# Self attention with per-head row tiles fed by SBUF-to-SBUF transfers, and a merged block in the second cross attention

### What does this kernel compute?

```python
def _L0_attn_ref(x, q_weight, v_weight, out_w, out_b):
    ...
    q = jnp.einsum('tbm,mhd->tbhd', x, q_weight)
    k = jnp.einsum('tbm,mhd->tbhd', x, q_weight)
    qq = jnp.sum(q * q, axis=-1)
    kk = jnp.sum(k * k, axis=-1)
    qk = jnp.einsum('tbhd,sbhd->tsbh', q, k)
    squared_dist = qq[:, None] + kk[None, :] - 2.0 * qk
    attn_logits = -squared_dist * scale
    attn_weights = jax.nn.softmax(attn_logits, axis=1)
    A = jnp.einsum('mhd,nhd->hmn', q_weight, q_weight) * scale
    XA = jnp.einsum('tbm,hmn->tbhn', x, A)
    PXA = jnp.einsum('tsbh,sbhm->tbhm', attn_weights, XA)
    PXAV = jnp.einsum('tbhm,mhd->tbhd', PXA, v_weight).reshape(x.shape[0], x.shape[1], -1)
    return PXAV @ out_w.T + out_b
...
def _L1_xattn_ref(q, k, v, Wq, Wk, Wv, Wo):
    ...
    qh = (q @ Wq).reshape(B_, Sq, N_HEAD, D_K).transpose(0, 2, 1, 3)
    kh = (k @ Wk).reshape(B_, Sk, N_HEAD, D_K).transpose(0, 2, 1, 3)
    vh = (v @ Wv).reshape(B_, Sk, N_HEAD, D_V).transpose(0, 2, 1, 3)
    scores = jnp.einsum('bhqd,bhkd->bhqk', qh, kh) / jnp.sqrt(jnp.float32(D_K))
    attn = jax.nn.softmax(scores, axis=-1)
    ctx = jnp.einsum('bhqk,bhkd->bhqd', attn, vh)
    ctx = ctx.transpose(0, 2, 1, 3).reshape(B_, Sq, N_HEAD * D_V)
    return ctx @ Wo
...
    x = _layernorm(x + _L0_attn_ref(x, ...), axis=-1)
    x = _layernorm(x + _L0_xattn_ref(ctx_1024, ctx_1024, x, ...), axis=-1)
    x = _layernorm(x + _L0_ffn_ref(x, ...), axis=-1)
    x = _layernorm(x + _L1_attn_ref(x, ...), axis=-1)
    x = _layernorm(x + _L1_xattn_ref(x, ctx_1024, ctx_1024, ...), axis=-1)
    x = _layernorm(x + _L1_ffn_ref(x, ...), axis=-1)
```

### What does the change do?

Self attention works in chunks of four steps. x comes from DRAM already transposed; the queries of a chunk are one product of 512 columns, their squares are summed by another, and ScalarE writes both to SBUF. SyncE then distributes them with 64 transfers from SBUF to SBUF for each chunk, to the rows 32 r to 32 r + 9 of two operand tiles: 8 rows of a head each, and one row of sums of squares (the other row stays 1). The scores of a step are 32 products over 10 rows with 64 columns. The bias is added to x on GpSimd, the row statistics are formed behind each residual sum, and their transposition to the other layout is two products at the end. The context's values and the second cross attention become one block: the norm's statistics, the product of the key and query weights and the value chunks share it, the reload of the values waits for the chunks that it needs, and key tiles lie in the memory of the weights.

```diff
-def row_stats(nc, st):
...
-    plan = Steps(N, 2, 2, 3)
+    CH = 4
+    CT = CH * 128
+    C = N // CH
+    KR = HD + 2
+    plan = Steps(N, 8, 4, 8, unroll=8)
     PARTS = 8
...
+        xq = f.sb("xq", [D, 2, CT])
...
+        qT = f.sb("qT", [128, 2, CT])
+        sq = f.sb("sq", [128, CT])
+        aT = f.sb("aT", [H, 2, CT])
+        ka = f.sb("ka", [128, 2, G, CT])
+        qa = f.sb("qa", [128, 2, G, CT])
...
+        KIN = 16 * 4 * R * G
+        sums = dram["sums"]
...
-            for part, sem in ((slice(0, FIRST), first_in), (slice(FIRST, N // 2), landed), (slice(N // 2, N), landed)):
+            def chunk_in(sb, sem, c):
+                sp.dma_start(sb[:, c % 2, :], dram["xT"][:, CT * c:CT * c + CT]).then_inc(sem[c % 2], 16)
...
+            parts = [slice(8 * i, 8 * i + 8) for i in range(N // 8 - 1)] + [slice(N - 8, N - 4), slice(N - 4, N)]
+            chunk_in(xq, xq_in, 0)
+            chunk_in(xv, xv_in, 0)
+            chunk_in(xq, xq_in, 1)
+            sp.dma_start(xa[:, 0:FIRST, :], dram["x"][:, 0:FIRST, :]).then_inc(first_in, 16)
+            for c in range(C):
+                slot = c % 2
+                if c >= 2:
+                    sp.wait_ge(k_in[slot], KIN * (c // 2))
+                sp.wait_ge(q_sb, 8 * c + 8)
+                if c + 2 < C:
+                    sp.wait_ge(q_ps, 4 * c + 4)
+                    chunk_in(xq, xq_in, c + 2)
+                sp.wait_ge(a_sb, 4 * c + 4)
+                if c == 0:
+                    sp.dma_start(xa[:, FIRST:N, :], dram["x"][:, FIRST:N, :]).then_inc(landed, 16)
+                if c >= 2:
+                    sp.wait_ge(s_ps, 8 * CH * (c - 1))
+                else:
+                    sp.wait_ge(ones, 4)
+                for r in range(R):
+                    for g in range(G):
+                        q_src = qT[32 * r + HD * g:32 * r + HD * g + HD, slot, :]
+                        a_src = aT[G * r + g:G * r + g + 1, slot, :]
...
+                        sp.dma_start(ka[32 * r + HD:32 * r + HD + 1, slot, g, :], a_src).then_inc(k_in[slot], 16)
...
+            def q_rows(n, s):
+                slot = s // CH
+                act.wait_ge(q_ps, n + 12)
+                if not isinstance(n, int) or n >= 0:
+                    act.wait_ge(k_in[slot], (KIN // 8) * n + (KIN - (KIN // 2) * slot))
+                    act.wait_ge(a_ps, n + 8)
+                nc.scalar.activation(qT[:, slot, :], ps_q[:], ACT.Copy).then_inc(q_sb, 4)
+                nc.scalar.activation(sq[:], ps_q[:], ACT.Square).then_inc(q_sb, 4)
+            def a_rows(n, s):
+                slot = s // CH
+                act.wait_ge(a_ps, n + 11)
+                nc.scalar.activation(aT[:, slot, :], ps_q[0:H, :], ACT.Copy).then_inc(a_sb, 4)
             def exps(n, s):
-                done(act, s_ps, n)
+                done(act, s_ps, n, 8)
+                if not isinstance(n, int) or n >= 3:
...
+            def queries(n, s):
+                slot = s // CH
+                if not isinstance(n, int) or n >= -4:
+                    pe.wait_ge(a_sb, n + 8)
+                pe.wait_ge(xq_in[slot], 2 * n + (32 - 8 * slot))
+                nc.tensor.matmul(ps_q[:], st.w["a_wq"][:], xq[:, slot, :], start=True, stop=True).then_inc(q_ps, 4)
+            def squares(n, s):
+                pe.wait_ge(q_sb, 2 * n + 22)
+                nc.tensor.matmul(ps_q[0:H, :], st.w["a_half"][:], sq[:], start=True, stop=True).then_inc(a_ps, 4)
...
+            def scores(n, s):
+                i, slot = s % CH, s // CH
+                if i == 0:
+                    pe.wait_ge(k_in[slot], (KIN // 8) * n + (KIN - (KIN // 2) * slot))
+                done(pe, p_sb, n - 1)
+                done(pe, oT_sb, n - 4)
                 for g in range(G):
-                    last = nc.tensor.matmul(ps_q[:, g, :], st.w["a_wq3"][:, g, :], xT[:, s, :], start=True, stop=True)
-                last.then_inc(q_ps, 1)
-                done(pe, v_sb, n - 1)
-                nc.tensor.matmul(ps_v[:, 0:128], xT[:, s, :], val[:], start=True, stop=True).then_inc(v_ps, 1)
...
-                done(pe, ql_sb, n)
-                done(pe, p_sb, n - 1)
-                for g in range(G):
-                    for j in range(2):
-                        last = nc.tensor.matmul(
-                            ps_s[64 * j:64 * j + 64, g // 2, 256 * (g % 2):256 * (g % 2) + 256],
-                            ka[:, s, g, 64 * j:64 * j + 64], qb[:, s, g, :, 64 * j:64 * j + 64],
-                            start=True, stop=True)
-                last.then_inc(s_ps, 1)
+                    for r in range(R):
+                        for j in range(2):
+                            at = slice(128 * i + 64 * j, 128 * i + 64 * j + 64)
+                            last = nc.tensor.matmul(ps_s[64 * j:64 * j + 64, r, 64 * g:64 * g + 64],
+                                                    ka[32 * r:32 * r + KR, slot, g, at], qa[32 * r:32 * r + KR, slot, g, at],
+                                                    start=True, stop=True)
+                            if g == G - 1:
+                                last.then_inc(s_ps, 1)
             def attend(n, s):
                 done(pe, p_sb, n)
                 done(pe, v_sb, n)
                 done(pe, o_sb, n - 1)
-                pv = p[:, s].rearrange("p a (h t) -> p (a h) t", t=T)
...
-                done(dve, x_sb, n)
-                nc.vector.tensor_tensor(xa[:, n, :], ob[:], xa[:, n, :], ALU.add).then_inc(r_sb, 1)
+                done(dve, xb_sb, n)
+                nc.vector.tensor_tensor(xa[:, n, :], ps_out[:, 0:128], xa[:, n, :], ALU.add).then_inc(r_sb, 1)
+                done(dve, r_sb, n)
+                nc.vector.bn_stats(st.STATS[:, n, :], xa[:, n, :]).then_inc(st_sb, 1)
...
-def phase_v(nc, st, dram):
...
-                sp.wait_ge(gone[r], 16 * len(range(r, VCHUNKS, RING)))
+                sp.dma_start(dram["vo"][H * VC * m:H * (VC * m + stored(m)), :].rearrange("(k h) e -> k (h e)", h=H),
+                             vb[0:stored(m), m % RING, :]).then_inc(gone[m % RING], 16)
+            def rows_of(n, s):
+                upto = min((n * SC + SCP - 1) // VC + 1, VCHUNKS) if isinstance(n, int) else VCHUNKS
+                for r in range(RING):
+                    if len(range(r, upto, RING)):
+                        sp.wait_ge(gone[r], 16 * len(range(r, upto, RING)))
+                done(sp, y_ps, n - 4)
+                src = dram["vo"][bass.ds(n * SC * H, 128 * PC), :].rearrange("(c p) e -> p c e", p=128)
+                sp.dma_start(vo[:, s], src).then_inc(vo_in[s], 16)
+            def step(n, s):
+                if plan.has(n + 2):
+                    rows_of(n + 2, (s + 2) % 4)
+            plan.run(sp, step)
...
+            pe.wait_ge(va_sb, 2 * VCHUNKS)
+            pe.wait_ge(vd_sb, 2 * VCHUNKS)
...
-                row_stats(nc, st)
-                norm_rows(nc, st, "norm_b")
+                phase_a(nc, st, dram, second + later)
                 phase_b(nc, st, dram)
-            last = place(nc, held, st, dram, ("e_",))
+            st.EW = held.enter_context(nc.sbuf_tensor("EW", [128, 4 * H * D], F32))
+            last = [(st.EW[0:DK, :], dram["heads"])]
...
             norm_rows(nc, st, "norm_c")
             phase_c(nc, st, dram, last)
             norm_rows(nc, st, "norm_d")
             phase_d(nc, st, dram)
-            phase_v(nc, st, dram)
-            norm_rows(nc, st, "norm_e")
             phase_e(nc, st, dram)
...
```

More of the change, by code:

```diff
@@ L164, in _, with phase_a @@
             nc.scalar.activation(std[:], v[:], ACT.Sqrt).then_inc(std_ready, 1)
-def phase_a(nc, st, x, sums, later):
-    G, HG, T = 4, 4, B
+def phase_a(nc, st, dram, later):
+    G, R, T = 4, 4, B
     N = S // 2
-    plan = Steps(N, 2, 2, 3)
+    CH = 4
[3 more added lines that the diff above has]
+    plan = Steps(N, 8, 4, 8, unroll=8)
     PARTS = 8
@@ L213, in phase_a @@
+        xq_in, xv_in, k_in = (f.sems(*(f"{n}{i}" for i in range(2))) for n in ("xq_in", "xv_in", "k_in"))
         block = f.block()
-        x_h = x.rearrange("t (n j) d -> j t n d", j=2)
-        r_h = sums.rearrange("t (n j) d -> j t n d", j=2)
-        back = sums.rearrange("t p d -> p t d")
+        KIN = 16 * 4 * R * G
+        sums = dram["sums"]
         c2 = 2.0 / float(np.sqrt(HD))
@@ L234, in _, with bring @@
-            sp.wait_ge(back_in, 16 * PARTS)
+                    dst = sums[2 * part.start + j:2 * part.stop:2].rearrange("n t d -> t n d")
+                    sp.dma_start(dst, xa[64 * j:64 * j + 64, part, :]).then_inc(stored, 16)
+            def bring(i, part):
+                sp.wait_ge(stored, 32 * (i + 1))
+                rows = slice(2 * part.start, 2 * part.stop)
+                sp.dma_start(st.X[rows], sums[rows]).then_inc(back_in, 16)
+            parts = [slice(8 * i, 8 * i + 8) for i in range(N // 8 - 1)] + [slice(N - 8, N - 4), slice(N - 4, N)]
@@ new lines, in _ @@
+            chunk_in(xq, xq_in, 0)
[21 more added lines that the diff above has]
```

(138 more changed lines are left out.)

256 lines of the change are left out of this document (89 added, 167 removed).

### Where does the old version spend its time?

How to read it: one execution, slowest core, us unless ns; L and a number is a source line. 1 busy time by engine, 2 the same in 40 slices (tenths; PEclk the granted TensorE clock), 3 DMA queues, 4 the chain that set the end, 5 groups by cost and what they waited for, 6 DMA issues and landing times. The chain is left out here.

```text
span 2392.8 us, 47175 instructions
## 1 busy us (share of the span) xinstructions
PE 2090.4 (87%) x15299; PEld 1443.6 (60%) x15299; DVE 1498.9 (63%) x3032; ACT 1177.4 (49%) x2251; POOL 840.1 (35%) x742
## 2 busy tenths in 40 slices
PE   6999993899998899999998999958999999972763
PEld 5777772566666444444443774427888888861542
DVE  4666665899997355544443893324666666656575
ACT  4666661688887333333333663324555555542223
POOL 1222221566665233333333440002444444434120
PEclk9999996799999899999999999978999999995776
DMA  8121121100000331111110005742322322211002
GB/s 184 18 35 18 18 35 31 43 8 7 7 8 1 99 120 71 59 48 71 71 71 36 0 1 209 302 172 60 88 85 79 88 78 86 87 51 41 1 1 71
DMA packets 140463, 152.98 MB, mean 64 GB/s; under 512 B 6620, under 2 KB 128476, under 8 KB 130780
## 3 DMA queue, kind: packets, MB, share of 16 engines
q1 hardware_dynamic: 139820, 151.54, 20.9%
q10 hardware_dynamic: 576, 0.59, 0.1%
HBM read 103.06 MB, written 49.05 MB: 64 GB/s over the span
## 5 line engine op out<-in xcount | busy, mean ns | idle before, releaser
L1504 POOL TENSOR_TENSOR e_pn<-e_p,e_rc 128x1232 f32<-128x1232 f32 x64 | 219.3, 3427 | 229.7 <-DVE e_rc L1678 229.7
L827 POOL TENSOR_TENSOR c_gu<-c_tb,c_sg 128x512 f32<-128x512 f32 x128 | 161.8, 1264 | 331.5 <-PE c_ps_y L872 166.2
L961 ACT ACTIVATE c_sg<-c_ps_a 128x512 f32<-128x512 f32 x160 | 95.5, 597 | 239.1 <-PE c_ps_b L857 238.9
L405 DVE TENSOR_SCALAR a_qb<-a_y,w_a_mask 128x512 f32<-128x512 f32 x192 | 137.2, 767 | 109.5 <-ACT a_y L278 109.5
L1631 ACT ACTIVATE e_pT<-e_ps_t 128x512 f32<-128x512 f32 (+1 forms) x192 | 100.0, 523 | 165.5 <-PE e_ps_t L1561 165.5
L1572 PE MATMUL e_ps_y<-e_vo,e_pT 128*128 128x128 f32 x1280 | 173.8, 275 | 2.8 <-DVE X L1683 1.8
L1675 DVE TENSOR_REDUCE e_rs<-e_p 128x16 f32<-128x1232 f32 x64 | 91.9, 1436 | 134.0 <-ACT e_p L1624 134.0
L1541 PE MATMUL e_ps_k<-cT,e_g 128*128 (+1 forms) x1024 | 171.4, 301 | 5.0 <-ACT e_kk L1618 5.0
L648 ACT ACTIVATE b_pT<-b_ps_t 77x512 f32<-77x512 f32 x256 | 144.8, 590 | 61.1 <-PE b_ps_t L580 56.4
L856 PE MATMUL c_ps_a<-c_h,w_c_w 128*128 128x512 f32 x320 | 166.8, 603 | 0.0
L857 PE MATMUL c_ps_b<-c_h,w_c_w 128*128 128x512 f32 x320 | 164.3, 595 | 0.0
(11 more groups left out here) (378 smaller groups left out, 4573.6 us busy)
## 6 DMA issues: line engine op xcount, KB each, us to landing
e_vo<-vo_dram SPq DMA_DIRECT2D x64, 640.0 KB, 4.5
vo_dram<-v_vb SPq DMA_DIRECT2D x38, 1024.0 KB, 3.9
c_cb<-cb_dram SPq DMA_DIRECT2D x32, 1024.0 KB, 5.7
sums_dram<-a_xa SPq DMA_DIRECT2D x16, 256.0 KB, 3.5
X<-sums_dram SPq DMA_DIRECT2D x8, 512.0 KB, 7.6
out_dram<-X SPq DMA_DIRECT2D x8, 512.0 KB, 4.5
CTX<-ctx_dram SPq DMA_DIRECT2D x1, 2464.0 KB
b_ct<-ctxT_dram SPq DMA_DIRECT2D x32, 77.0 KB, 1.9
```

The source lines that it names most:

```text
L405: last = nc.vector.tensor_scalar(qb[:, s, :, h, :], y[:, s], st.w["a_mask"][:, h:h + 1], None, ALU.mult)
L827: nc.gpsimd.tensor_tensor(gu[:, i % GR, :], tb[:, i % 2, :], sg[:, q, :], ALU.mult).then_inc(gp_sb, 1)
L1504: nc.gpsimd.tensor_tensor(pn[:, s % 2, 0:SC, :], p[:, s % 2].rearrange("p h k -> p k h"), rc[:, s % 2].unsqueeze(1).to_broadcast([S, SC, H ...
```

### How long did it take before?

| what | before |
|---|---|
| median of 3 runs | 2393.38 us |
| the profiled execution's own time | 2394.59 us |
| span of the profile | 2392.8 us |
| TensorE products / weight loads, busy | 2090.4 us (87%) / 1443.6 us (60%) |
| VectorE / ScalarE / GpSimd, busy | 1498.9 / 1177.4 / 840.1 us |
| granted TensorE clock, mean share of full speed | 0.931 |
| TensorE busy from 200 to 300 us (self attention) | 97.06 us, clock 1.00 |
| TensorE busy from 380 to 410 us (row statistics, norm) | 0.00 us, clock 0.50 to 0.61 |
| the 64 BATCH_NORM_STATS2 of row_stats on VectorE | 15.3 us |
| TensorE busy from 410 to 420 us (phase_b begins) | 1.99 us, clock 0.50 |
| TensorE busy from 1590 to 1610 us (behind phase_v) | 0.00 us, clock 0.50 |

### Did it help?

The edit cost 16.2% of the run time.

The changed kernel takes 2782.48 us (median of 4 runs, 2780.16 to 2784.37) against 2393.2 us (4 runs): the ratio is 1.1624, with a 95% interval of 1.1604 to 1.1645. It is slower by 389 us.

A forecast was written before the change was run, and what follows sets the result against it. SyncE's issuing of 1024 transfers was taken to bound self attention, losing 97 us, with about 35 us back from the merged block: 2393 + 97 - 35, about 2455 us. Predicted 2450 us, range 2335 to 2540.

The forecast's parts named there:

- That SyncE's issuing would be the pace: Self attention: SyncE alone issues 64 transfers a chunk, 1024 in all, and so paces 16 chunks at 440 us; slower 0.74.
- The issue at 0.40 us: Self attention: each SyncE transfer estimated at 0.40 us to issue, 26 us a chunk, where TensorE needs 20.
- the 508 us that the prediction's sum gave: Self attention until the second stage's products: 440 us for 16 chunks plus about 13, 15 and 40.
- About 2 us for a chunk's other transfers and waits: Self attention: about 2 us a chunk on top of the 26 us of issues.
- The ends of the stage: Self attention: about 13 us to first operand, 15 for later weights, 40 for last chunk and way back of sums.
- 411: Kernel before: second stage begins its products at about 411 us, so the new 508 us loses 97 us.
- A step of about 4.9 us on TensorE: Self attention: a two-position step falls from 5.45 to about 4.9 us, which alone would bring 35 us.
- the 2.2 us put down: Self attention: a step's new scores, 64 records at 35 ns each, about 2.2 us against 1.95.
- The clock was named as a risk: Self attention: TensorE will pause within each chunk and its clock may fall there; no size given.
- The strongest way to the other side: Self attention: one- or eight-row transfers issue under 0.3 us, TensorE paces, time near 2315 us; faster in all 0.22.
- The merged block, 35 us back: Second cross attention: removes most of a 27.6 us TensorE standstill and 7.2 us of setup, keeps the clock up; about 35 us.
- The 7.2 us of setup behind it: Second cross attention: setup behind the 27.6 us standstill, 7.2 us, counted among what the merged block mostly removes.

### Why was the prediction wrong?

**The main cause.** The kernel became slower because one engine, SyncE, issues 1024 short transfers from SBUF to SBUF, and each holds it for 0.53 or 0.66 us: 41 us for each chunk of four steps, whose pace was 47.1 us, where the kernel before did four steps in 21.8. In the changed kernel self attention and its statistics ended 421 us later, and the merged block gave 31 us back. With half of the same transfers issued by ScalarE the kernel took 2507.36 instead of 2782.48 us, and with those of 14 of the 16 chunks left out 2527.8 us. Those 255 to 275 us are well over half of the 389 lost. With the transfers left out and the clock kept up the kernel took 2419.08 us, which with the 30 us that the merged block gives is still about 56 us above the kernel before in self attention; the transfers of the first two chunks, 42 us each, and the added products were in that run, and this rest was not taken apart.

**That SyncE's issuing would be the pace, and the kernel slower.** Right: the direction, the engine and the count of transfers. The DMA engines were 13% busy in the changed kernel (300 to 400 us) and 29% once two engines issued, so the transport had room.

**The issue at 0.40 us, 26 us in a chunk.** This is the step that failed, by its size. It was read from 64 KB loads out of DRAM, 0.43 us each, and a 16 KB store from SBUF to DRAM, 0.32 us, and carried over to transfers with both ends in SBUF, of which the kernel before has none in the rows read. Nor was 0.43 the longest issue in that trace: loads of 512 KB took 0.60 us. With the source of half of the transfers changed to DRAM, the same shapes issue in 0.47 and 0.25 us, 0.36 on average, so with that source 0.40 would have held; from SBUF the average is 0.60, and 0.64 with the gap. The difference of 0.24 us, 1024 times, is 246 us, most of the 328 by which phase_b's first product came later (836 us) than the 508 us that the prediction's sum gave.

**About 2 us for a chunk's other transfers and waits.** Too small: 47.1 - 41 is 6, which is another 57 us or so over the stage. TensorE computes the values of the next step ahead of the scores of this one, their load stood behind the chunk's 64 transfers, and SyncE waits for those scores before it fills the slot again. With that load alone moved ahead, the pace was 44.0 us and the kernel took 2731.62 us, 51 less.

**The ends of the stage: 13 us to the first operand, 15 for the later weights, 40 for the way back of the sums.** All a little short: the first transfer starts at 19 us, the later weights hold the third chunk back by about 19, and phase_b begins 54 us behind the last chunk's transfers, 24 us more together. On the other side of the difference, the kernel before begins phase_b at 415.6 us and not at 411, which makes the loss 4.6 us smaller.

**A step of about 4.9 us on TensorE, 20 us in a chunk.** Not kept over the whole loop in any run. The scores were cheaper than the 2.2 us put down, 0.91 us at full clock and 1.29 us as the kernel ran. But the clock was near half: with the transfers of the first two chunks alone a step without projections took 6.48 us, and 8.1 us a step over the whole loop. When two useless products filled the 1.18 us in which TensorE waits for VectorE in each step, the same step took 4.40 us, 6.0 us a step over the whole loop with the added products in it, and the kernel 2419.08 instead of 2527.8 us. The clock was named as a risk, without a price. In the changed kernel itself TensorE waits 14.4 to 20.9 us for each chunk (300 to 600 us), so there this cost lies behind SyncE's; and issuing half of the transfers from ScalarE took 275 us off with the clock as low as before, 0.53. The clock is most of why the kernel without the later transfers stayed slower than the kernel before: 109 of 133 us.

The Trainium skill, "TensorE: Matmul & The Clock Gate", section "HAM oscillation — how this bites in real kernels", tells of a kernel in which the wait for data between bursts of products throttles the clock anew each time. The trace agrees in part: 0.52 was granted, with 14.5 us of waiting between two chunks, but the clock stayed low between the waits too, where the attention products took 1.90 us instead of 1.11. The run with the transfers of two chunks alone adds that here the waits for VectorE and the loop's pauses were enough.

**The strongest way to the other side: issues under 0.3 us, so that TensorE paces the stage and the kernel takes 2315 us.** It did not come: only a 1-row transfer out of DRAM was that short, 0.25 us. The time it names would also have missed, since it took TensorE's step at full clock: without 14 chunks' transfers the kernel took 2527.8 us.

**The merged block, 35 us back.** Near: 31.1 us between the traces, and 30 us when it was put alone into the kernel before (2363.73 us). The pause of 27.64 us fell to 1.12, as said. The 7.2 us of setup behind it were not removed but moved ahead of the value chunks, where the way to the first chunk product grew from 9.2 to 17.6 us. What made up for that is the clock behind the chunks, 0.94 instead of 0.73, which the prediction named without a price: without the pause and the setup, the way to the first transposition of probabilities is 27.6 us instead of 32.8.

### What carries over to other kernels?

Count the transfers that one engine issues, and price them from an issue with the same source, destination and shape; at half a microsecond each, many short transfers pace a stage while the DMA engines are mostly idle. Spread the issues over the engines that can issue, and put a load that frees a waiting engine ahead of a long batch. Fewer and larger transfers are another way, which was not run here. When a change opens short waits on TensorE, price its products at the lower clock too: here, with most of the transfers left out, a wait of 1.18 us in each step and a pause every 8 steps came with about half speed for the whole stage.

### What did the runs show of the hardware that was not expected?

- The issue of a transfer into SBUF depends on its source: 0.68 us (8 rows of 2 KB) and 0.54 us (one row) from SBUF, 0.47 and 0.25 us from DRAM, in one trace. A store from SBUF to DRAM, 16 KB like the 8 rows, issued in 0.32 us in the kernel before.
- Two engines issue side by side and slow each other little: 0.66 and 0.54 us alone, 0.68 to 0.71 and 0.56 to 0.66 us together, at one place of the trace. The Trainium skill, "DMA: Bandwidth & Descriptors", section "Issuing engines are not separate DMA queues", says that issuing from several engines saves no more than the time that the sequencer takes to start a transfer, usually little beside the transfer; here that time was the pace, and splitting it gave 275 us.
- 64 records of 10 rows and 64 columns, spread over four row tiles and two column halves, take 0.91 us at full clock, 14 ns each, less than the 35 ns of a record of the attention products at that clock (32 in 1.11 us).
- At the end of the 8-step loop TensorE stood still for 2.6 to 7.2 us with the later transfers left out, and for about 3 us with half of them issued by ScalarE, ended by nothing that the profile shows. The loop of the kernel before, of two steps, shows no such pause from 100 to 400 us. No run isolates it.
